# Splitting the output weights and making the first output product in the last heads turn of a two-layer attention kernel

## The chip, the cores and the metric

The kernel runs on the 8 cores of one Trainium2 chip. Each core computes 4 of the 32 batches and all cores run the same program. The time is the device time of the slowest core, in us. Before the change it is 1387.52 us, the median of three runs (1386.72 to 1389.13). Each core has five engines that run side by side, each with its own queue of instructions in a fixed order: TensorE (matmul; PE in the profile, and PEld its weight loads), VectorE (DVE), ScalarE (ACT), GpSimd (POOL) and SyncE (SP), which here issues all DMAs. An instruction waits on semaphores, and all behind it in its queue wait with it.

## The reference

x is (32, 128, 1024): 32 batches of 128 rows. Each of four blocks adds its result to x; `_layernorm` normalises rows.

```python
x = x + _L0_xattn_ref(_layernorm(x), ctx, ctx, Wq, Wk, Wv, Wo, bo, g)   # linear attention
x = x + _L0_ffn_ref(_layernorm(x), ...)     # top 8 of 256 slots, mixed, times a gate
x = x + _L1_xattn_ref(_layernorm(x), ctx, ctx, Wq, Wk, Wv, Wo)
x = x + _L1_ffn_ref(_layernorm(x), sign, scale)

# _L1_xattn_ref: 32 query heads of 32 columns, 8 key heads, each for 4 query heads
scores = jnp.einsum('bhqd,bhkd->bhqk', q, k) * scale
probs = jax.nn.softmax(scores, axis=-1)
out = jnp.einsum('bhqk,bhkd->bhqd', probs, v)
return out.transpose(0, 2, 1, 3).reshape(b, sq, DIM) @ Wo
# _L1_ffn_ref
return jnp.einsum('bsi,io->bso', x, sign) * jax.nn.softplus(scale)
```

All arithmetic is float32.

## The kernel before, in words

The program has three stages with a barrier between them. The first (`layer0_attention`, to about 1075 us) is the attention of layer 0; nothing in it changes. The second (`layer0_ffn_layer1_heads`) makes the mixture block of layer 0 and the heads of layer 1. The third (`layer1_out_and_ffn`) makes the output product of layer 1 and the last block.

Every large product is made from parts: `product` (L88) splits a float32 operand in a high part, rounded to fp32r, and a low part, the rest, and adds three matmuls: high by high, high by low, low by high. So each weight matrix and each left side must be split first: ACT casts the high part, and DVE (or POOL) subtracts it from the raw tile to get the low one. A product of a 128 x 1024 tile with a 1024 x 1024 matrix has 8 tiles t, 2 halves of 512 columns and 3 matmuls each, 48 in all.

**Second stage.** `schedule` (L1346) runs turns n = -2 to 4. In turn n, batch n is at its heads (`i`), n+1 at its queries and keys (`qk`), n+2 at its mixture (`ffn`), n+3 at its start (`first`), and n-1 (`before`) at its last values. Turn 3, the last heads turn, has only the heads of batch 3 and the end of batch 2; turn 4 only the end of batch 3. A turn has steps s = 0 to 9, and each engine's function `turn` says, by hand, what it issues in which step. The heads of a batch are 8 groups g of 4 query heads that share a key head. Per group: TensorE makes the scores in one of two PSUM banks (`score`), DVE takes each head's maximum, subtracts it into a buffer of `prob` (`less_max`), ACT takes the exponential (`exp_scores`), DVE sums it and inverts the sum (`invert_sum`), POOL multiplies (L1427), TensorE transposes (`turn_probs`, three steps later), ACT copies the result (`copy_probT`), and for every four groups TensorE multiplies with the values (`weigh_values`), ACT copies the result to `o` (`copy_out`) and SP stores it to `o_scratch` in DRAM. The tile `o` is there once, so `copy_out` waits for the store of the batch before. `score` for group g waits until DVE has taken group g-2 out of its bank.

In turn 3, SP first loads the output weights and then the sign weights of the last block, in 4 DMAs of 1 MB each (L1381), and only then stores `o` of batch 2 (L1388). A barrier ends the stage after the store of batch 3.

**Third stage.** SP loads attention outputs and x2 in turn, two buffers each. ACT first makes softplus of the scale (L2061, L2063), then splits the output of batch 0, casts the 8 tiles of the output weights, splits batch 1 and casts the 8 sign tiles. DVE subtracts behind it (L2111), and TensorE starts the output product of batch 0 tile by tile as the low parts come:

```python
for t in range(KT):
    if i.index == 0 and half == 0:
        pe.wait_ge(s_low, t + 1)
```

Then, per batch i: the sum x3 and its statistics (`add_o`, DVE), the norm's scalars (POOL, L1990 to L1996), the normalised tile h (ACT, L2078), 8 transposes (L2036), cast and subtraction of the turned tile (L2083, L2122), the product with the signs (48 matmuls) and the sum y (L2128). On TensorE the order of step i is: first half of output product i+1, transposes of i, second half of output product i+1, sign product of i.

## Time and profile before

| what | value |
|---|---|
| median of three runs | 1387.52 us |
| profiled execution | 1387.9 us; span 1386.1 us on its slowest core |
| spans of the 8 cores | 1373.9 to 1386.1 us |
| busy over the span | PE 92%, DVE 84%, POOL 72%, ACT 68% |
| second stage (from the table load at 1075.5 us) | to 1267.8 us |
| third stage | 1267.8 to 1386.1 us |

The span goes from the first to the last instruction of a core. "Busy" is the time in which an engine runs an instruction, with waits left out; a matmul's record is longer than the distance to the next one, since they overlap. A bracket behind a row of the time-ordered view gives the idle time of that engine just before and what ended it. The granted clock is TensorE's, 1.00 being 2.4 GHz.

### The profile page before, as it was taken

How to read it: one execution, taken by the hardware profiler on the slowest of the kernel's cores; microseconds unless marked ns; L12 is line 12 of the kernel's file. 1: busy time of each engine (PE TensorE's matmuls, PEld its weight loads, DVE VectorE, ACT ScalarE, POOL GpSimd, SP SyncE). 2: the span in 40 equal slices, each digit the busy share in tenths (PEclk: the TensorE clock that was granted, in tenths of full speed). 3: DMA queues.
4: the chain of work that ended last, by engine and by line, in shares of the span. 5: the costliest groups of instructions: out<-in, count | busy, mean ns of one | idle time of the engine just before them, and what ended most of it. 6: DMA issues, size and time to landing. Idle time of an engine off the chain costs nothing. (4 is left out here: it accounts for less than half of the span.)

```text
span 1386.1 us, 19408 instructions; the slowest of 8 cores (1373.9 to 1386.1 us)
## 1 busy us (share of the span) xinstructions
PE 1281.6 (92%) x6442; PEld 956.2 (69%) x6442; DVE 1158.7 (84%) x1575; ACT 942.5 (68%) x1562; POOL 995.1 (72%) x770
## 2 busy tenths in 40 slices
PE   4899999999999999999999999999898588874898
PEld 3577777777777777777777777777676466652686
DVE  4899999999999999999999999999853788974612
ACT  4587788787877887878778778787761456655310
POOL 2589999999999999999999989998962312222210
PEclk8899999999999999999999999999998699996999
DMA  5766565655655466556454565556611501154020
GB/s 137 137 141 148 152 140 129 129 120 112 136 118 107 111 130 124 123 113 137 116 106 111 130 128 119 115 129 132 144 51 42 182 31 39 38 184 166 0 76 31
DMA packets 166183, 156.57 MB, mean 113 GB/s; under 512 B 11842, under 2 KB 145796, under 8 KB 164804
## 3 DMA queue, kind: packets, MB, share of 16 engines
q1 hardware_dynamic: 166084, 155.33, 47.6%
q8 instruction: 52, 0.85, 0.3%
q14 instruction: 47, 0.39, 0.1%
HBM read 78.74 MB, written 9.44 MB: 64 GB/s over the span
## 5 line engine op out<-in xcount | busy, mean ns | idle before, releaser
L673 POOL TENSOR_TENSOR a_q_T_lo<-a_q_T_raw,a_q_T_hi 128x512 fp32r<-128x512 f32 x256 | 330.0, 1289 | 52.1 <-ACT a_q_T_raw L986 52.0
L756 PE MATMUL a_qT_and_c<-a_k_expT,a_ctxT 128*128 128x512 f32 x512 | 265.4, 600 | 2.8 <-issue 2.8
L665 POOL TENSOR_TENSOR a_q_sm<-a_q_sm,a_q_inv 128x1024 f32<-128x1024 f32 x128 | 243.8, 1905 | 8.6 <-DVE a_q_inv L1150 8.6
L985 ACT CAST a_q_T_hi<-a_qT_and_c 128x512 fp32r<-128x512 f32 x256 | 150.0, 586 | 94.1 <-PE a_qT_and_c L764 91.3
L764 PEld LDWEIGHTS a_qT_and_c<-a_ident,a_q_sm 128*128 128x128 f32 x1024 | 125.4, 144 | 67.6 <-issue 59.6
L971 ACT ACTIVATE a_k_exp<-a_k_bank,a_k_neg 128x1024 f32<-128x1024 f32 x126 | 141.5, 1123 | 42.3 <-DVE a_k_neg L1126 42.2
L1126 DVE TENSOR_REDUCE a_k_neg<-a_k_bank 128x1 f32<-128x1024 f32 x126 | 150.3, 1193 | 20.1 <-PE a_k_bank L92 20.1
L1146 DVE TENSOR_REDUCE a_q_sum<-a_q_sm 128x16 f32<-128x1024 f32 x128 | 153.8, 1202 | 13.1 <-ACT a_q_sm L976 13.1
L1140 DVE TENSOR_TENSOR a_q_sm<-a_q_wide,a_q_neg 128x1024 f32<-128x1024 f32 x128 | 156.8, 1225 | 4.4
L1137 DVE TENSOR_REDUCE a_q_neg<-a_q_wide 128x16 f32<-128x1024 f32 x128 | 150.6, 1176 | 10.6 <-PE a_q_wide L92 10.6
L764 PE MATMUL a_qT_and_c<-a_ident,a_q_sm 128*128 128x128 f32 x1024 | 155.2, 274 | 2.4 <-ACT a_q_T_raw L986 2.4
L1132 DVE STREAM_TRANSPOSE a_k_blocks<-a_k_exp 128x1024 f32<-128x1024 f32 x128 | 154.7, 1227 | 0.4
L986 ACT COPY a_q_T_raw<-a_qT_and_c 128x512 f32<-128x512 f32 x256 | 152.3, 595 | 0.0
L90 PE MATMUL a_k_bank<-a_ctx_hi,a_wkT_hi 128*128 128x512 f32 x252 | 130.4, 518 | 21.7 <-ACT a_k_exp L971 11.5
L976 ACT ACTIVATE a_q_sm<-a_q_sm 128x1024 f32<-128x1024 f32 x128 | 136.6, 1067 | 5.6 <-DVE a_q_sm L1140 5.6
L90 PE MATMUL a_q_wide<-a_wqT_hi,a_xn_hl_hi 128*128 128x512 f32 x256 | 112.1, 438 | 1.7 <-DVE a_q_sm L1140 1.7
L756 PEld LDWEIGHTS a_qT_and_c<-a_k_expT,a_ctxT 128*128 128x128 f32 x512 | 89.1, 189 | 21.8 <-issue 8.7
L92 PE MATMUL a_q_wide<-a_wqT_hi,a_xn_hl_lo 128*128 128x512 f32 x256 | 101.6, 397 | 0.0
L92 PE MATMUL a_k_bank<-a_ctx_hi,a_wkT_lo 128*128 128x512 f32 x252 | 101.2, 401 | 0.0
L91 PE MATMUL a_q_wide<-a_wqT_lo,a_xn_hl_hi 128*128 128x512 f32 x256 | 100.6, 393 | 0.0
L90 PE MATMUL a_o_bank<-a_q_T_hi,a_mix_hl_hi 128*128 128x512 f32 x256 | 100.2, 391 | 0.0
L92 PE MATMUL a_o_bank<-a_q_T_hi,a_mix_hl_lo 128*128 128x512 f32 x256 | 100.0, 391 | 0.0
(278 smaller groups left out, 2910.0 us busy)
## 6 DMA issues: line engine op xcount, KB each, us to landing
a_k_expT<-a_k_blocks SPq DMA_DIRECT2D x512, 128.0 KB, 3.3
a_ctx_raw<-in_ctx_dram SPq DMA_DIRECT2D x32, 512.0 KB, 7.4
a_x<-in_x_dram SPq DMA_DIRECT2D x32, 512.0 KB, 6.5
a_ctxT<-in_ctx_T_dram SPq DMA_DIRECT2D x32, 512.0 KB, 4.6
b_wq_raw<-in_L_xattn_Wq_dram SPq DMA_DIRECT2D x8, 512.0 KB, 9.7
wo_raw<-in_L_xattn_Wo_dram SPq DMA_DIRECT2D x4, 1024.0 KB, 10.8
sign_raw<-in_L_ffn_sign_dram SPq DMA_DIRECT2D x4, 1024.0 KB, 20.0
x_scratch<-a_o SPq DMA_DIRECT2D x4, 512.0 KB, 2.7
```

Source lines behind the costliest of these rows:

```text
L90: nc.tensor.matmul(out, lhs[0], rhs[0], start=first, stop=False)
L92: return nc.tensor.matmul(out, lhs[1], rhs[0], start=False, stop=last)
L665: nc.gpsimd.tensor_tensor(sm, sm, q_inv[n % 2][:, :].unsqueeze(2).to_broadcast([P, 2 * H0, D0]), ALU.mult).then_inc(q_normed, 1)
L673: nc.gpsimd.tensor_tensor(lo, raw, hi.bitcast(F32), ALU.subtract).then_inc(q_low, 1)
L756: nc.tensor.matmul(c_bank[:, :], ctxT[i % 2][:, m], k_expT[i % 2][:, m], start=(m == 0), stop=(m == KT - 1)).then_inc(c_step, 1)
L764: mm = nc.tensor.transpose(qT_bank[:, t * P:(t + 1) * P], q_sm[s // 2 % NPAIR][:, at:at + P], ident[:, :])
L986: nc.scalar.copy(raw, qT_bank[:, :]).then_inc(q_stored, 1)
L1126: nc.vector.tensor_reduce(k_neg[:, t:t + 1], key_bank(i, t)[:, :], AX.X, ALU.max, negate=True).then_inc(k_maxed, 1)
L1132: nc.vector.transpose(k_blocks[i % 2][:, :, t], k_exp[t % NKE][:, :].rearrange("p (b n) -> p b n", n=QUAD)).then_inc(k_turned, 1)
L1137: nc.vector.tensor_reduce(q_neg[n % 2][:, :], qv, AX.X, ALU.max, negate=True).then_inc(q_maxed, 1)
L1140: nc.vector.tensor_tensor(q_sm[n % NPAIR][:, :].rearrange("p (h d) -> p h d", d=D0), qv, q_neg[n % 2][:, :].unsqueeze(2).to_broadcast([P, ...
L1146: nc.vector.tensor_reduce(q_sum[n % 2][:, :], q_sm[n % NPAIR][:, :].rearrange("p (h d) -> p h d", d=D0), AX.X, ALU.add).then_inc(q_summed, 1)
```

## The change

- **Output weights.** In turn 3 ACT casts and DVE subtracts the 8 tiles of the output weights, in steps 4 to 9 (`WO_SPLIT_AT`). The weights' high part, two high and low output tiles and two raw output tiles get their places already in the second stage.
- **Output product 0.** In turn 3, between its first two and last two weight loads, SP loads the outputs of batches 0 and 1. ACT casts them in steps 2 and 6, POOL subtracts behind groups 3 and 7, and TensorE makes the whole output product of batch 0 in steps 6 to 9 (`WO_USED_AT`), in a PSUM tile that the third stage keeps. The sign loads now stand behind the store of `o`.
- **Even groups.** The maximum is taken negated. For even g, ACT takes the exponential straight from the scores in PSUM, one head (128 columns) at a time, with the maximum as its bias and the sum as a second output; DVE's subtraction and sum remain for odd g alone. The next score in an even bank waits for the exponential. The scale of the scores is put into the copy of q.
- **Two output tiles.** `o` is there twice; `copy_out` waits for the store of two batches ago.
- **Third stage.** TensorE begins with output product 1; after the transposes of batch 0 comes product 2 whole, around those of batch 1 product 3, and no output product around those of batches 2 and 3. Two PSUM tiles alternate for the output product. ACT casts the sign weights, splits batch 2 after the fourth, and makes softplus after the eighth, ahead of the first h. DVE's steps of softplus stand behind the sign subtractions.

The diff without its unchanged lines, and without the hunks on tile places and the loads of the third stage (eight columns of indentation are taken off):

```diff
@@ -40,6 +40,8 @@
+WO_SPLIT_AT = {4: (0,), 5: (1,), 6: (2,), 7: (3,), 8: (4, 5), 9: (6, 7)}
+WO_USED_AT = {6: (0,), 7: (1,), 8: (2, 3), 9: (4, 5, 6, 7)}
@@ -1376,16 +1384,24 @@
-            for name, tile, loaded in zip(("L1_xattn_Wo", "L1_ffn_sign"), next_raw, next_loaded):
-                for n in range(0, KT, 2):
-                    sp.dma_start(tile[:, n:n + 2], w[name][:, n:n + 2]).then_inc(loaded, 16)
+            need(sp, x2_made, i, 1)
+            for n in range(KT // 2):
+                if n == 2:
+                    for b in range(2):
+                        need(sp, o_out, Batch(b), 1)
+                        sp.dma_start(f.out_raw[b][:, :, :].rearrange("p t c -> p (t c)"),
+                                     o_dram[b]).then_inc(next_loaded[0], 16)
+                sp.dma_start(next_raw[0][:, 2 * n:2 * n + 2], w["L1_xattn_Wo"][:, 2 * n:2 * n + 2]).then_inc(s_raw[n], 16)
-            sp.dma_start(o_dram[before.index], o_sb[:, :, :].rearrange("p a b -> p (a b)")).then_inc(o_out.sems[before.odd], 16)
+            sp.dma_start(o_dram[before.index], o_sb[before.odd][:, :, :].rearrange("p a b -> p (a b)")).then_inc(o_out.sems[before.odd], 16)
+        if i is not None and i.index == OWN - 1:
+            for n in range(0, KT, 2):
+                sp.dma_start(next_raw[1][:, n:n + 2], w["L1_ffn_sign"][:, n:n + 2]).then_inc(next_loaded[1], 16)
@@ -1416,6 +1432,11 @@
+    def low_out(b):
+        pool.wait_ge(f.uq_high_made, 3 + b)
+        (hi, lo), raw = f.out_hl[b], f.out_raw[b]
+        nc.gpsimd.tensor_tensor(lo[:, :, :], raw[:, :, :], hi[:, :, :].bitcast(F32), ALU.subtract).then_inc(f.uq_low_made, 1)
     def start(eng, i):
@@ -1426,6 +1447,8 @@
+                if i.index == OWN - 1 and g in (3, 7):
+                    low_out(g // 4)
@@ -1489,10 +1512,10 @@
-        if g >= 2:
-            need(pe, s_less, i, g - 1)
+        if g % 2 == 0:
+            need(pe, s_exped, i if g >= 2 else i.before(1), (g - 1) % NG)
-            need(pe, s_less, i.before(1), NG - 1 + g)
+            need(pe, s_less, i if g >= 2 else i.before(1), (g - 1) // 2 if g >= 2 else NG // 2)
@@ -1521,6 +1544,16 @@
+    def project_out(t):
+        if t == 0:
+            need(pe, x2_made, Batch(OWN - 1), 1)
+            pe.wait_ge(f.uq_low_made, 3)
+        pe.wait_ge(s_wq_low, KT + t + 1)
+        for half in range(2):
+            cols = slice(half * HALF, (half + 1) * HALF)
+            product(nc, wide[:, cols], [m[:, t] for m in f.out_hl[0]], [f.wo_hi[:, t, cols], wq[0][:, t, cols]],
+                    t == 0, t == KT - 1)
     def start(eng, i):
@@ -1563,6 +1596,9 @@
+            if i is not None and i.index == OWN - 1:
+                for n in WO_USED_AT.get(s, ()):
+                    project_out(n)
@@ -1624,7 +1660,7 @@
     def copy_q(i, half):
-        nc.scalar.copy(q[:, half * HALF:(half + 1) * HALF], q_bank[half][:, :]).then_inc(q_copied.sem, 1)
+        nc.scalar.mul(q[:, half * HALF:(half + 1) * HALF], q_bank[half][:, :], float(D1) ** -0.5).then_inc(q_copied.sem, 1)
     def high_qT(i):
@@ -1634,8 +1670,18 @@
     def exp_scores(i, g):
-        need(act, s_less, i, g + 1)
-        nc.scalar.activation(prob[:, g % 4], prob[:, g % 4], ACT.Exp, scale=float(D1) ** -0.5).then_inc(s_exped.sem, 1)
+        if g % 2:
+            need(act, s_less, i, (g + 1) // 2)
+            nc.scalar.activation(prob[:, g % 4], prob[:, g % 4], ACT.Exp).then_inc(s_exped.sem, 1)
+            return
+        need(act, s_maxed, i, g + 1)
+        need(act, p_turned, i if g >= 4 else i.before(1), (g - 3) % NG)
+        need(act, s_inverted, i if g >= 2 else i.before(1), (g - 1) % NG)
+        for r in range(REP):
+            part = slice(r * P, (r + 1) * P)
+            op = nc.scalar.activation(prob[:, g % 4, part], score_bank[g % 2][:, part], ACT.Exp,
+                                      bias=s_max[g % 2][:, r:r + 1], accum_out=s_sum[g % 2][:, r:r + 1])
+        op.then_inc(s_exped.sem, 1)
     def copy_probT(i, g):
@@ -1647,8 +1693,17 @@
     def copy_out(i, n):
-        need(act, o_out, i.before(1), 1)
-        nc.scalar.copy(o_sb[:, n], out_bank[:, :]).then_inc(o_copied.sem, 1)
+        need(act, o_out, i.before(2), 1)
+        nc.scalar.copy(o_sb[i.odd][:, n], out_bank[:, :]).then_inc(o_copied.sem, 1)
+    def high_wo(n):
+        act.wait_ge(s_raw[n // 2], 16 * 3)
+        need(act, q_ready, Batch(OWN - 1), 2)
+        nc.scalar.copy(f.wo_hi[:, n], next_raw[0][:, n]).then_inc(s_wq_high, 1)
+    def high_out(b):
+        act.wait_ge(next_loaded[0], 16 * 2)
+        nc.scalar.copy(f.out_hl[b][0][:, :, :], f.out_raw[b][:, :, :]).then_inc(f.uq_high_made, 1)
     def start(eng, i):
@@ -1669,6 +1724,11 @@
+            if i is not None and i.index == OWN - 1:
+                for n in WO_SPLIT_AT.get(s, ()):
+                    high_wo(n)
+                if s in (2, 6):
+                    high_out(s // 4)
@@ -1802,8 +1862,12 @@
     def less_max(i, g):
+        if g % 2 == 0:
+            need(dve, s_exped, i if g >= 2 else i.before(1), (g - 1) % NG)
-        nc.vector.tensor_reduce(s_max[g % 2][:, :], sv, AX.X, ALU.max).then_inc(s_maxed.sem, 1)
+        nc.vector.tensor_reduce(s_max[g % 2][:, :], sv, AX.X, ALU.max, negate=True).then_inc(s_maxed.sem, 1)
+        if g % 2 == 0:
+            return
@@ -1811,16 +1875,22 @@
-                                ALU.subtract).then_inc(s_less.sem, 1)
+                                ALU.add).then_inc(s_less.sem, 1)
     def invert_sum(i, g):
-        nc.vector.tensor_reduce(s_sum[g % 2][:, :], prob[:, g % 4].rearrange("p (r k) -> p r k", r=REP),
-                                AX.X, ALU.add).then_inc(s_summed.sem, 1)
-        need(dve, s_summed, i, g + 1)
+        if g % 2:
+            nc.vector.tensor_reduce(s_sum[g % 2][:, :], prob[:, g % 4].rearrange("p (r k) -> p r k", r=REP),
+                                    AX.X, ALU.add).then_inc(s_summed.sem, 1)
+            need(dve, s_summed, i, (g + 1) // 2)
+    def low_wo(n):
+        dve.wait_ge(s_wq_high, KT + n + 1)
+        nc.vector.tensor_tensor(wq[0][:, n], next_raw[0][:, n], f.wo_hi[:, n].bitcast(F32),
+                                ALU.subtract).then_inc(s_wq_low, 1)
     def start(eng, i):
@@ -1833,6 +1903,9 @@
+            if i is not None and i.index == OWN - 1:
+                for n in WO_SPLIT_AT.get(s, ()):
+                    low_wo(n)
@@ -1978,11 +2056,9 @@
     def split_o(i):
-        need(pool, o_high, i, 1)
-        need(pool, o_in, i, 1)
-        need(pool, o_ready, i.before(2), 1)
-        nc.gpsimd.tensor_tensor(o_hl[i.odd][1][:, :, :].rearrange("p t c -> p (t c)"), o_in_sb[i.odd][:, :],
-                                o_hl[i.odd][0][:, :, :].rearrange("p t c -> p (t c)").bitcast(F32), ALU.subtract).then_inc(o_low.sem, 1)
+        need(pool, o_high, i.before(2), 1)
+        hi, lo = o_hl[i.odd]
+        nc.gpsimd.tensor_tensor(lo[:, :, :], o_raw[i.odd][:, :, :], hi[:, :, :].bitcast(F32), ALU.subtract).then_inc(o_low.sem, 1)
     def norm(i):
@@ -1996,13 +2072,12 @@
     def fill(eng, i):
-        split_o(i)
-        split_o(i.after())
+        split_o(Batch(2))
     def step(eng, i, nxt):
-        if nxt is not None and nxt.index < OWN - 1:
-            split_o(nxt.after())
+        if i.index == 0:
+            split_o(Batch(3))
@@ -2012,38 +2087,39 @@
     def out_proj(i, half):
-            need(pe, o_low, i, 1)
-            need(pe, x3_made, i.before(1), 1)
+            need(pe, o_low, i.before(2), 1)
+            need(pe, x3_made, i.before(2), 1)
-            if i.index == 0 and half == 0:
-                pe.wait_ge(s_low, t + 1)
-            mm = product(nc, o_wide[:, cols], [m[:, t] for m in o_hl[i.odd]], [m[:, t, cols] for m in wo],
+            mm = product(nc, o_wide[i.odd][:, cols], [m[:, t] for m in o_hl[i.odd]], [m[:, t, cols] for m in wo],
     def fill(eng, i):
-        out_proj(i, 0)
-        out_proj(i, 1)
+        out_proj(Batch(1), 0)
+        out_proj(Batch(1), 1)
     def step(eng, i, nxt):
-        if nxt is not None:
-            out_proj(nxt, 0)
+        later = nxt.after() if nxt is not None and nxt.index < OWN - 1 else None
+        if later is not None and i.index > 0:
+            out_proj(later, 0)
-        if nxt is not None:
-            out_proj(nxt, 1)
-        if i.index == 0:
-            pe.wait_ge(s_low, 2 * KT)
+        if later is not None and i.index == 0:
+            out_proj(later, 0)
+        if later is not None:
+            out_proj(later, 1)
+                if i.index == 0 and half == 0:
+                    pe.wait_ge(s_low, t + 1)
@@ -2053,21 +2129,21 @@
 def _(act):
     def split_o(i):
-        need(act, o_in, i, 1)
-        need(act, o_ready, i.before(2), 1)
-        nc.scalar.copy(o_hl[i.odd][0][:, :, :].rearrange("p t c -> p (t c)"), o_in_sb[i.odd][:, :]).then_inc(o_high.sem, 1)
-    act.wait_ge(s_soft_dve, 2)
-    nc.scalar.activation(soft[:, 2:3], soft[:, 1:2], ACT.Exp, scale=-1.0).then_inc(s_soft_act, 1)
-    act.wait_ge(s_soft_act, 1)
-    nc.scalar.activation(soft[:, 3:4], soft[:, 2:3], ACT.Ln, bias=1.0).then_inc(s_soft_act, 1)
-    split_o(Batch(0))
-    for loaded, raw, (high, low) in zip(weights_loaded, weights_raw, (wo, sign)):
-        act.wait_ge(loaded, 16 * KT // 2)
-        for n in range(KT):
-            nc.scalar.copy(high[:, n], raw[:, n]).then_inc(s_high, 1)
-        if high is wo[0]:
-            split_o(Batch(1))
+        need(act, o_in, i.before(2), 1)
+        nc.scalar.copy(o_hl[i.odd][0][:, :, :], o_raw[i.odd][:, :, :]).then_inc(o_high.sem, 1)
+    def softplus():
+        act.wait_ge(s_soft_dve, 2)
+        nc.scalar.activation(soft[:, 2:3], soft[:, 1:2], ACT.Exp, scale=-1.0).then_inc(s_soft_act, 1)
+        act.wait_ge(s_soft_act, 1)
+        nc.scalar.activation(soft[:, 3:4], soft[:, 2:3], ACT.Ln, bias=1.0).then_inc(s_soft_act, 1)
+    act.wait_ge(weights_loaded[1], 16 * KT // 2)
+    for n in range(KT):
+        if n == KT // 2:
+            split_o(Batch(2))
+        nc.scalar.copy(sign[0][:, n], weights_raw[1][:, n]).then_inc(s_high, 1)
+    softplus()
     def fill(eng, i):
@@ -2076,8 +2152,8 @@
-        if nxt is not None and nxt.index < OWN - 1:
-            split_o(nxt.after())
+        if i.index == 0:
+            split_o(Batch(3))
@@ -2099,20 +2175,19 @@
+    for n in range(KT):
+        dve.wait_ge(s_high, n + 1)
+        high, low = (m[:, n] for m in sign)
+        nc.vector.tensor_tensor(low, weights_raw[1][:, n], high.bitcast(F32), ALU.subtract).then_inc(s_low, 1)
+        if n == 2:
+            add_o(Batch(0))
-    for n in range(2 * KT):
-        dve.wait_ge(s_high, n + 1)
-        high, low = (m[:, n % KT] for m in (wo if n < KT else sign))
-        nc.vector.tensor_tensor(low, weights_raw[n // KT][:, n % KT], high.bitcast(F32), ALU.subtract).then_inc(s_low, 1)
-        if n == 2 * KT - 4:
-            add_o(Batch(0))
-    dve.wait_ge(s_low, 2 * KT)
     def fill(eng, i):
```

## Rows read from the trace of the kernel before

**Rows 1.** Busy time by stretch (us; busy and count of PE, PEld, DVE, ACT, POOL; clock; DMA)
```profile
1166.00:1201.20 35.20, 31.43 (x163) 22.65 (x162) 33.15 (x72) 19.46 (x39) 9.49 (x12) 0.97 0.07 23
...
1238.60:1267.80 29.20, 15.71 (x74) 7.52 (x74) 16.54 (x32) 10.74 (x19) 8.31 (x8) 0.82 0.56 212
1267.80:1303.80 36.00, 21.10 (x72) 15.21 (x72) 25.01 (x24) 20.10 (x23) 9.22 (x11) 0.77 0.21 73
```

**Rows 2.** Chain that ended last, last stage: start, duration (us), what
```profile
1268.22 4.92 DMA c_o<-o_scratch
...
1275.19 12.74 DVE wide_weights L2111 x8
...
1289.62 0.43 PE c_o_wide L90
...
1303.83 1.09 PE c_t_wide L2036 x8
...
1367.15 0.89 PE c_t_wide L2036 x8
...
1370.39 0.50 PE c_s_wide L90
...
1381.71 1.28 DVE c_y L2128
```

**Rows 3.** Instructions in order of time, edges of the last heads turn: start, duration, what
```profile
1238.63 0.69 DVE L1806 TENSOR_REDUCE b_s_max<-b_score 128x4 f32<-128x512 f32 x1
...
1264.09 0.59 ACT L1651 COPY b_o<-b_out 128x512 f32<-128x512 f32 x1 [2.05 <-PE b_out L1520]
...
1267.83 0.34 SPq L1950 DMA_DIRECT2D c_soft<-in_L_ffn_scale_dram  x1
```

**Rows 4.** Instructions in order of time, start of the last stage
```profile
1270.99 1.28 ACT L2063 ACT_TABLE_LOAD   x1
...
1274.12 7.67 ACT L2068 CAST c_wo_hi<-wo_raw 128x1024 fp32r<-128x1024 f32 x8
1274.36 2.35 POOL L1984 TENSOR_TENSOR c_o_hl_lo<-c_o,c_o_hl_hi 128x1024 fp32r<-128x1024 f32 x1 [5.48 <-ACT c_o_hl_hi L2058]
```

**Rows 5.** Tile wo_raw: duration min/median/max in ns, first and last start; its landing
```profile
L2111 DVE TENSOR_TENSOR wide_weights<-wo_raw,c_wo_hi x8: 1211/1212/3400, 1275.2 to 1286.7; 128x1024 fp32r<-128x1024 f32 x8
L1381 SPq DMA_DIRECT2D wo_raw<-in_L_xattn_Wo_dram x4: 332/430/1849, 1226.2 to 1227.5; - x4
...
DMA to landing us min/median/max: 6.1/10.8/15.2
```

**Rows 6.** Instructions of DVE in order of time, one group of the last heads turn
```profile
1247.00 0.69 DVE L1812 TENSOR_TENSOR b_prob<-b_score,b_s_max 128x512 f32<-128x512 f32 x1
1247.61 0.68 DVE L1818 TENSOR_REDUCE b_s_sum<-b_prob 128x4 f32<-128x512 f32 x1
1248.32 0.18 DVE L1823 RECIPROCAL b_s_inv<-b_s_sum 128x4 f32<-128x4 f32 x1
1248.42 0.66 DVE L1806 TENSOR_REDUCE b_s_max<-b_score 128x4 f32<-128x512 f32 x1
```

**Rows 7.** Instructions in order of time: ACT and POOL rows used as prices
```profile
500.57 0.20 ACT L971 ACTIVATION_READ_ACCUMULATOR a_k_exp<-a_k_bank,a_k_neg 128x1 f32 x1
...
501.61 1.18 ACT L1001 ACTIVATE a_mix_hl_raw<-a_o_bank,a_k_inv 128x128 f32<-128x128 f32 x4
...
1248.58 1.04 POOL L1427 TENSOR_TENSOR b_prob<-b_prob,b_s_inv 128x512 f32<-128x512 f32 x1 [1.07 <-DVE b_s_inv L1823]
...
1255.62 0.63 ACT L1638 ACTIVATE b_prob<-b_prob 128x512 f32<-128x512 f32 x1
```

**Rows 8.** Instructions in order of time, second half of turn 1
```profile
1189.92 2.79 DVE L1751 TENSOR_TENSOR b_k_diag_lo<-b_out,b_k_diag_hi 32x512 fp32r<-32x512 f32 x4 [0.60 <-ACT b_k_diag_hi L1620]
...
1195.02 1.98 PE L226 MATMUL a_k_bank<-ffn_wvuT,b_mixT 64*128 64x512 f32 x4
...
1199.25 1.28 DVE L1793 SCALAR_TENSOR_TENSOR b_x<-a_k_bank,b_gate,a_xn_hl_raw 128x1024 f32<-128x1024 f32 x1
```

49 lines of the change are left out of this document (29 added, 20 removed).

## The prediction

> **What bounds the kernel now.** I read four views in this order: the busy time by stretch, the chain of waits of the last stage, the instructions in order of time at a few places, and single lines for prices. The table by stretch [rows 1] shows three regimes. In a heads turn that also carries the query and mixture work (35.2 us), DVE is busy 33.15 us and TensorE 31.43: both nearly full, ACT only 19.46. In the last heads turn and its tail (29.2 us) nothing is full. In the first 36.0 us of the last stage TensorE works 21.1 us, partly at the lower clock (granted 0.77); after that the chain runs on TensorE with one short break. So time can be won before the first transposition of the last stage and in the last heads turn, and behind that only by taking TensorE work away.
>
> The chain [rows 2] says what fills those 36 us: the load of the first attention output (4.92 us), then eight subtractions for the low half of the output weights (12.74), then the first output product at half clock (0.43 us a matmul; later 48 of them take 11.3, from 1370.39 to 1381.71, 0.235 each), then the norm, and the transposes start at 1303.83. I call the last stage's start T0: 1267.83 [rows 3]. The first transposition is at T0+36.0, the last product ends at T0+113.9, the span at T0+118.3.
>
> **Part 1, the last stage.** The change takes out of it 8 casts on ACT, 8 subtractions on DVE, one output product of 48 matmuls, and the splits of two output tiles. What it now does, from T0:
>
> - TensorE starts the second output product at T0+1.0, as soon as the identity is made. 48 matmuls at 0.235 are 11.3; after the idle boundary the first 7 or 8 take 0.43, 1.5 us more. It ends at about 13.8.
> - ACT casts the sign weights (0.96 apart, 7.67 for eight [rows 4]) and splits an output tile after the fourth. DVE subtracts behind it: three lows of 1.21 [rows 5] by 4.9, then the sum, statistics and aggregate of batch 0 (the x2 load, 4.92 us like the chain's, is just there) to 8.0, then five lows. POOL's split of that output tile (2.35 [rows 4]) runs from 6.9 to 9.3 and holds the first of these five until then. The lows end at 15.3.
> - Softplus stands in ACT's queue ahead of the first normalised tile and waits for DVE's scalar steps, which stand behind the lows. Two scalar steps on DVE to 15.7, then Exp, the table load of 1.28 [rows 4] and Ln: 17.4. The norm on POOL is ready at 12.9 and waits. The tile is one more activation of 1024 columns, like the casts but with a scale per row; I take 1.25: 18.7. Transposes start at T0+18.8 against 36.0, after 5 us of TensorE idleness.
> - From there: transposes 1.09 (1.75 at half clock) [rows 2], output product 2 with its first four matmuls slow (12.0), then ffn 0, product 3 and ffn 1 (11.3 each), their transposes 0.9. Before, an output product lay between the transposes of batch 2 and its ffn product and hid the cast and subtraction of the turned tile; now that product is one batch earlier, and batch 2 shows the stall that batch 3 already has, from 1368.04 to 1370.39, 2.35 us [rows 2]. The sum with two such stalls: 75.7 against 77.9 before.
>
> The last product ends at 18.8 + 75.7 = T0+94.5 against 113.9: **19.3 us less** from T0 to the end (99.0 for 118.3). Bounds: if the load is late or POOL and DVE collide twice, the first transposes come 2.4 later (17 gained); if softplus does not hold the first tile, they come 4.5 sooner, right behind the norm (24 gained).
>
> **Part 2, the even groups in four turns.** DVE drops, for an even group, the subtraction and the sum: 0.61 from subtraction to sum and 0.71 from sum to reciprocal in steady pace [rows 6], 1.32 a group, 5.3 a turn. ACT gets four exponentials of 128 columns with an accumulator read for one of 512 columns (0.63 [rows 7]). The trace has no such exponential. Nearest rows [rows 7]: four 128-column activations from PSUM with a scale per row take 1.18, which is the lower bound; with an accumulator read (0.20) behind each, and nothing of it hidden, 1.98 is the upper one. I take the middle, 1.57, as such a read begins before its activation has ended: about 1.0 more than now. Score g+2 of an even group now waits for this exponential, not for the subtraction: 0.9 us later per link, but TensorE runs a full step ahead of DVE there.
>
> What does it save in the first three turns? A turn of 35.2 us has TensorE at 31.43, so at most 3.8. At its end, the key subtraction of DVE waits for ACT's cast (0.60 [rows 8]), which waits for TensorE's key transposition: DVE can be 1.4 earlier there. Behind it lie one even group's 1.32, the gates, and the sum of the mixture (L1793 at 1199.25), which with 1.32 + 1.4 less could start at 1196.5 but waits for TensorE's value product (1195.02 + 1.98 [rows 8]). That makes 2.1; ACT's longer first exponential delays the query copy by 0.3. I take 1.8 for each of turns 0 and 1. In turn 2 TensorE has no gap in its middle and only the end gains, about half of 1.32: 0.7. **4.3 us** in all; bounds 6.5 gained and, if ACT's queue lengthens things, 1.5 lost.
>
> **Part 3, the last heads turn.** Here 8 casts (0.96), 8 subtractions, two output-tile casts and 48 matmuls are added. I count from the first maximum (1238.63 [rows 3]); before, T0 is at 29.2. Today DVE sets the pace, 2.11 a group [rows 6]. The added waits tie the engines in a ring: in steps 4 to 7 ACT's weight cast stands behind the exponential and the copy, DVE's weight subtraction stands behind nothing but that cast and ahead of the next maximum, and the next exponential needs that maximum. Nothing on either queue can pass. Steps 0 to 3 take the ACT pace (1.57, 0.6, copies of 0.6, the tile cast 1.0): maximum 4 at 6.8, exponential 4 and a copy to 9.7, cast 0 to 10.8, subtraction 0 to 12.0. Then the ring: odd step (subtraction and exponential 0.6, copy 0.5, cast 1.0, low 1.2, maximum 0.7, two hand-overs) about 4.1 to 4.7, even step (exponential 1.6, cast 1.0, low 1.2, maximum and subtraction 1.3) about 5.2. Subtractions 1, 2, 3 end near 17.7, 22.3, 27.0. The last four come back to back, as casts 4 to 7 are done by 31.6: with 27.8 for the last reciprocal and 4 x 1.21 they end at 32.7 without disturbance.
>
> The price of POOL: one row shows a weight subtraction of 3.40 beside the median 1.21, where a POOL subtraction of 2.35 ran (1274.36) [rows 4, 5]: 2.2 for a meeting. Here low_out(0) still has 1.0 to run at subtraction 0 (already 13.0 then), and low_out(1) falls into the last four: 1.0 + 2.2. So the last subtraction ends at 34.9, its matmuls at 36.2, then turn 0.6, copy 0.6, value product 1.1, copy 0.6: 39.2, and 3.15 to T0 as before (1264.68 to 1267.83 [rows 3]): 42.4. **13.2 us more.** Without meetings the product itself ends at 34.5 and it is 10.5; with TensorE at half clock throughout, rival B, 20.8. The Trainium skill, SBUF — State Buffer, section "Who interferes with whom", says that a VectorE instruction with two SBUF inputs and a GpSimd instruction that reads SBUF shut each other out for a whole instruction. By that rule the normalisation of group 7 (1.04 [rows 7]) costs another 1.0, and the slip would be 14.2 instead of 13.2. The trace agrees with the rule in the row of 3.40.
>
> The output loads: their 3 MB lie in front in the queue; the four weight loads of 1 MB each were issued from 1226.2 and landed in 6.1 to 15.2 us [rows 5], and the issue stays 12.4 before the first maximum, so the tiles are there by 2.7 at the latest, and the cast of tile 0 comes at 5.6. Cover 3 us; past it, each us is one us of turn. The sign loads, now behind the output store, have 4 MB and 30 us. The second output tile removes the wait of the copy for the store; the turn is built anew, so nothing more is counted.
>
> **The sum.** -19.3 - 4.3 + 13.2 = -10.4. The profiled execution took 1387.9 (span 1386.1, 1.8 around); the median of the runs is 1387.52. So 1387.5 - 10.4 = 1377.
>
> **The rivals.**
>
> A, a larger gain, 1370: the subtractions meet no POOL work, so turn 3 slips by 10.5 only, and softplus does not hold the first tile (ready at 14.2 instead of 18.7, 4.5 us): -23.8 + 10.5 - 4.3 = -17.6. For it: the norm is ready at 12.9. Against: ACT's queue is in order. 0.22.
>
> B, the ring runs with TensorE at 1.2 GHz: the tail stretch now is granted 0.82 with long gaps [rows 1], and 48 matmuls at 0.43 are 20.6. They stand ahead of the turns in TensorE's queue: tiles 2 and 3 end at 31.2, tiles 4 to 7 at 42.6, T0 at 50.0, slip 20.8: -19.3 + 20.8 - 4.3 = -2.8, 1385, just at the edge of no change. Against: 24 matmuls come nearly unbroken at the end. 0.14.
>
> C, slower: ACT becomes the bound of turns 0 to 2. Twelve longer exponentials, 1.04 each, stand in front of key casts and copies, and if all of it is on the path it is 12.5 with the 4.3 gone: -19.3 + 13.2 + 12.5 = +6.4, 1394. It decides from 6.1 us lost in these turns, half of that price. For it: the mixture copy stands behind exponential 6. Against: ACT is busy 19.46 of 35.2 and would be at 23.7. 0.11.
>
> **The numbers.** Forecast 0.53 (its own range 1373 to 1381), A 0.22, B 0.14, C 0.11. A measurement here tells about 0.2%, 2.8 us, from no change. Faster: the forecast, A and half of B, 0.80 with a little taken off for what I have not seen; same 0.08, from B; slower 0.12. The range goes from 1369 (A and a little more) to 1385.5 (half of B).
>
> **What would show it.** T0 near 1276.7; T0 to the end 99 us; first transposes 18.8 after T0, held by softplus on ACT; two stalls of 2.35 instead of one; in the last turn, DVE idle before each weight subtraction, waiting for ACT, and some subtractions over 2 us beside POOL; even exponentials 0.39 apart; turns 0 and 1 near 33.4 us. I am wrong if T0 comes later than 1291 or turns 0 to 2 grow.

## The result, and the profile after

The changed kernel takes 1379.88 us in the median, the kernel before, run beside it, 1387.15: the ratio is 0.9945, with a 95% interval of 0.9930 to 0.9959. Medians here and below leave out the slow executions, in which the cores of one die or both show a lower granted clock (one of four here, 1417.57). The profiled execution took 1379.91 us, with a span of 1378.1 on its slowest core, core 1. The forecast was 1377.0, with a range of 1369 to 1385.5.

To see where the time went I cut the trace of every core at the same events: the stores of the rows of x by SP (one at the end of each heads turn's mixture), the stores of the attention outputs, the first DMA issue of the last stage (T0), the end. The table gives means over the eight cores in us. "Last turn" here begins at the store of the third attention output, a few us before the first maximum from which the prediction counts, which doesn't matter for a difference.

| stretch | before | after | difference | forecast |
|---|---|---|---|---|
| up to the second x store | 1115.95 | 1116.20 | +0.2 | 0 |
| turn 0 | 40.12 | 37.45 | -2.7 | -1.8 |
| turn 1 | 40.71 | 38.21 | -2.5 | -1.8 |
| turn 2 | 39.50 | 39.98 | +0.5 | -0.7 |
| last turn, to T0 | 26.05 | 40.67 | +14.6 | +13.2 |
| T0 to the end | 117.37 | 101.98 | -15.4 | -19.3 |
| mean span | 1379.69 | 1374.47 | -5.2 | -10.4 |

The last stage gives 15.4 back and the last heads turn takes 14.6: the move of the weights is worth almost nothing, and nearly the whole gain is that of the even groups in turns 0 and 1. The time is that of the slowest core, and that one was 6.4 above the mean in the profiled run of before and 3.6 after, of which 3.6 and 3.1 lie ahead of the second x store, where nothing changes; so the two profiled executions differ by 8.0 (1387.9 to 1379.91). This pair is also a little unkind to the change: over the 27 executions of before that ran beside the experiments and the three of after, the mean spans are 1380.2 and 1373.8, 6.4 less.

The chain of waits of the last stage after (start, duration, what), the answer to [rows 2]; T0 is 1276.27 on this core:

```profile
1277.13 6.06 DMA b_out_raw<-o_scratch
...
1283.21 1.06 ACT b_out_hi L2133
...
1285.24 6.16 DVE wide_weights L2181 x4
...
1291.92 1.28 ACT L2139
...
1294.61 1.97 PE c_t_wide L2110 x8
1296.58 0.43 PE a_k_bank L92
...
1343.06 0.89 PE c_t_wide L2110 x8
...
1346.29 0.50 PE c_s_wide L92
...
1357.59 0.89 PE c_t_wide L2110 x8
...
1360.82 0.50 PE c_s_wide L92
...
1361.80 0.43 PE c_s_wide L92
...
1373.73 1.28 DVE c_y L2203
```

On this core, core 1, the transposes start at T0+18.3 (before, on core 5: T0+36.0), held by ACT's table load and the tile behind it. Two stalls follow (transposes at 1343.06 and 1357.59, 2.34 us each to the next product), where [rows 2] has one. At 1361.80 a matmul takes 0.43 again: the last product has lost the clock, which it had not before.

The last heads turn of core 1, instructions in order of time, DVE and POOL (start, duration, engine, line, operation; the bracket is idle time ahead and what ended it). The first maximum is at 1232.22:

```profile
1236.20 0.69 DVE L1868 TENSOR_REDUCE b_s_max<-b_score 128x4 f32<-128x512 f32 x1 [1.53 <-PE b_score L94]
...
1244.56 1.72 DVE L1892 TENSOR_TENSOR wide_weights<-wo_raw,b_wo_hi 128x1024 fp32r<-128x1024 f32 x1 [2.81 <-ACT b_wo_hi L1702]
...
1249.72 1.23 DVE L1892 TENSOR_TENSOR wide_weights<-wo_raw,b_wo_hi 128x1024 fp32r<-128x1024 f32 x1 [2.04 <-ACT b_wo_hi L1702]
...
1254.06 1.23 DVE L1892 TENSOR_TENSOR wide_weights<-wo_raw,b_wo_hi 128x1024 fp32r<-128x1024 f32 x1 [1.71 <-ACT b_wo_hi L1702]
...
1258.73 1.23 DVE L1892 TENSOR_TENSOR wide_weights<-wo_raw,b_wo_hi 128x1024 fp32r<-128x1024 f32 x1 [2.04 <-ACT b_wo_hi L1702]
...
1260.68 3.18 DVE L1892 TENSOR_TENSOR wide_weights<-wo_raw,b_wo_hi 128x1024 fp32r<-128x1024 f32 x2
...
1264.91 3.43 DVE L1892 TENSOR_TENSOR wide_weights<-wo_raw,b_wo_hi 128x1024 fp32r<-128x1024 f32 x2 [1.06 <-ACT b_wo_hi L1702]
```

```profile
1260.85 1.93 POOL L1448 TENSOR_TENSOR b_prob<-b_prob,b_s_inv 128x512 f32<-128x512 f32 x1 [3.03 <-DVE b_s_inv L1888]
1262.74 3.39 POOL L1438 TENSOR_TENSOR b_out_lo<-b_out_raw,b_out_hi 128x1024 fp32r<-128x1024 f32 x1
```

DVE sits idle before every one of the first four weight subtractions until ACT's cast is done: the ring of waits between the two queues that the prediction describes. The last two rows are POOL's, beside the last four subtractions: 1.93 where [rows 7] has 1.04, and 3.39 where [rows 4] has 2.35.

Busy time by stretch, turn 1 from one mixture sum to the next: busy us and count of TensorE, its weight loads, DVE, ACT and POOL, then the granted clock. First before, on its slowest core, then after:

```profile
1158.37:1199.25 40.88, 36.38 (x191) 27.06 (x190) 36.30 (x78) 22.80 (x46) 11.85 (x14) 0.96 0.09 33
```

```profile
1155.40:1193.46 38.06, 34.37 (x191) 25.77 (x190) 30.41 (x69) 26.37 (x74) 11.92 (x13) 1.00 0.10 36
1232.22:1276.27 44.05, 30.74 (x122) 19.98 (x122) 23.25 (x32) 23.55 (x57) 14.89 (x10) 0.81 0.45 168
```

DVE loses 6 us of work and ACT gains 3.6 (5.3 and 4.2 in the forecast). But TensorE, with the same 191 matmuls, is busy 2.0 us less: its clock is 1.00 instead of 0.96. The second row is the last turn from the first maximum to T0: 44.05 us.

### The profile page after: what moved, and what is told of

Read it like the earlier page. It is cut to its first block and busy times, and to the rows that moved or that the text cites. A ratio compares the mean times of both kernels' runs of the same rounds, so it can differ in the third digit from the quotient of the medians.

```text
span 1378.1 us, 19502 instructions; the slowest of 8 cores (1369.2 to 1378.1 us)
## 1 busy us (share of the span) xinstructions
PE 1280.6 (93%) x6442; PEld 958.5 (70%) x6442; DVE 1132.0 (82%) x1543; ACT 957.5 (69%) x1674; POOL 997.2 (72%) x770
```

## The experiments

All runs are compared with the kernel before on the same chip. Stage lengths are means over the eight cores, cut as in the table above.

**Even groups alone.** Before, with only the change of the even groups (exponential from the scores with four accumulator reads, no DVE subtraction and sum). In outline:

```diff
- need(act, s_less, i, ...)            # every group
+ if g % 2: ... one exponential of the difference, as before
+ else: four activations of 128 columns, bias=s_max, accum_out=s_sum
```

> The kernel before with the even groups on ACT and nothing else of the change. Mean over the 8 cores, from store to store: turn 0 (second to third x2 store) 40.1 before and 37.5 with the whole change; turn 1 40.7 and 38.2. Theory (DVE was the bound of these turns): 37.5 and 38.2 here too, turn 2 and the last heads turn within 1 us of before (39.5 and 26.1), last stage 117.4 as before; the time 5 us lower, 1382. Rival (ACT's longer exponentials give it back in the turns without mixture work): turn 2 or the last turn 2 us longer or more, the time within 2 us of before.

Measured: 1384.59, ratio 0.9977 (0.9965 to 0.9989). Turns 0 and 1 are 37.48 and 38.02, the last turn 26.94, the last stage 118.09; mean span 1376.70, 3.0 less. The two turns hold the whole gain, and it is the same as in the full change. Turn 2 is 39.79 against 39.50: nothing gained there, as in the full change. The median missed the expected 1382 by 2.6, by small losses of 0.3 to 0.9 in turn 2 and behind; two cores start their last product at half clock here, none before.

**All but the even groups.**

> The changed kernel with the even groups back on DVE; the rest of the change stays. Theory: turns 0 and 1 return to 40.1 and 40.7; the last heads turn (store of batch 2 to the start of the last stage, 26.1 before and 40.7 changed) is 39 to 40, since in its ring of waits an even group loses 1.0 of exponential on ACT and gains 0.6 of subtraction on DVE; last stage 102; the time about 1384. Rival (the longer exponentials are what makes the last turn long): the last turn falls to 36 or less, and the time is as with the whole change or lower.

Measured: 1385.69, ratio 0.9982 (0.9972 to 0.9993). Turns 0 and 1 are back at 40.14 and 40.62. The last turn is 41.79, the last stage 101.79: 15.7 lost and 15.6 gained, a mean span 0.4 under before. So the moved weights alone are worth next to nothing, 0.4 us in the stages and 0.2% in the median, and the turn without the even groups is longer by 1.1, where the theory had it 39 to 40: the longer exponential is not what stretches the last turn.

**The ring opened.** DVE's weight subtraction n is put one step behind ACT's cast n; ACT's order is as in the change.

```diff
+ WO_LOW_AT = {5: (0,), 6: (1,), 7: (2,), 8: (3,), 9: (4, 5, 6, 7)}
- for n in WO_SPLIT_AT.get(s, ()):  low_wo(n)     # DVE
+ for n in WO_LOW_AT.get(s, ()):    low_wo(n)
```

> The changed kernel with each of DVE's weight subtractions 0 to 3 issued one step later (steps 5 to 8; 4 to 7 in step 9), so that the next maximum no longer stands behind a cast; the work is the same. Theory (the ring of waits between ACT and DVE makes the last heads turn long): last heads turn 40.7 to 34.5, between 33 and 36, DVE's waits for the casts of 2 us each gone, last subtraction 6 us earlier; the time 1374. Rival (the amount of work on ACT, some 26 us, sets the turn): 39 or more, the time within 2 us of the changed kernel.

Measured: 1372.89, ratio 0.9894 (0.9868 to 0.9920); the last turn is 33.66, 7.0 less. DVE in order of time on core 1, first maximum at 1224.19:

```profile
1234.73 2.15 DVE L1893 TENSOR_TENSOR wide_weights<-wo_raw,b_wo_hi 128x1024 fp32r<-128x1024 f32 x1 [1.01 <-ACT b_wo_hi L1703]
...
1238.20 1.19 DVE L1893 TENSOR_TENSOR wide_weights<-wo_raw,b_wo_hi 128x1024 fp32r<-128x1024 f32 x1
...
1240.72 1.19 DVE L1893 TENSOR_TENSOR wide_weights<-wo_raw,b_wo_hi 128x1024 fp32r<-128x1024 f32 x1
...
1243.38 8.40 DVE L1893 TENSOR_TENSOR wide_weights<-wo_raw,b_wo_hi 128x1024 fp32r<-128x1024 f32 x5 [0.53 <-ACT b_wo_hi L1703]
```

The first five subtractions now end 2.5 to 3.4 us apart, and of the waits 1.01 and 0.53 are left. Nothing else was moved, so the ring is shown to cost 7 us. The clock moves with it, and how much of the 7 us is clock is not separated: on the three cores of either kernel whose first subtraction ends 12.7 us after the first maximum, T0 still comes at 42.7 and at 36.0, 6.7 apart. On core 1 the same 122 matmuls, from the first maximum to T0, are busy 24.18 us at a granted clock of 0.99, where the change has 30.74 at 0.81:

```profile
1224.19:1260.57 36.38, 24.18 (x122) 15.77 (x122) 24.16 (x32) 23.61 (x58) 16.80 (x11) 0.99 0.53 169
```

**The output tiles split early.** ACT's two casts of the output tiles go to steps 0 and 2 (from 2 and 6), POOL's subtractions behind groups 0 and 2 (from 3 and 7).

```diff
- if s in (2, 6): high_out(s // 4)        # ACT
+ if s in (0, 2): high_out(s // 2)
- if ... g in (3, 7): low_out(g // 4)     # POOL
+ if ... g in (0, 2): low_out(g // 2)
```

> The two output tiles are split at steps 0 and 2 of the last heads turn by ACT and behind groups 0 and 2 by POOL (in the changed kernel steps 2 and 6 and groups 3 and 7), so that POOL's two subtractions end before DVE's first weight subtraction. Theory (a weight subtraction that meets a POOL subtraction of two SBUF inputs takes 3.2 to 3.4 instead of 1.2, and the ring pays for it): from the store of the second last output to the last stage's start 40.7 becomes 37.5 us, no weight subtraction over 2 us except the one beside group 7's normalisation. Rival (the ring of hand-overs alone sets the length, the collisions lie in slack): 40 to 41 us. If the extra cast at step 0 is on the path: up to 1 us more.

Measured: 1380.05, ratio 0.9947 (0.9929 to 0.9964): no different from the change in time; the mean span is 1372.62 against 1374.47. The last turn is 37.97, 2.7 less, but 0.8 of that is my cut: the store at its start now stands behind the earlier cast (turn 2 is 40.75 against 39.98). From the first maximum to T0, which has no such shift, the change takes 43.40 and this run 41.65: 1.75 less, half of the theory's 3.2. On core 1 no subtraction but the one beside group 7's normalisation is long (ns, shortest, median, longest):

```profile
L1892 DVE TENSOR_TENSOR wide_weights<-wo_raw,b_wo_hi x8: 1196/1226/2064, 1245.7 to 1267.7; 128x1024 fp32r<-128x1024 f32 x8
```

On this core part of it is lost again: the last two subtractions now wait 2.01 us for ACT's casts instead of 1.06. These casts stand behind a copy that waits 2.27 us for TensorE in the change, and end 33.6 after the first maximum. Where no such wait comes in either kernel and the first subtraction ends by 12.7 (cores 2, 4 and 7 of the change, 3 and 7 of this run), T0 goes from 42.7 to 40.4: there the two meetings are worth 2.3.

**The stalls filled.** Nine matmuls without use stand between the transposes and the sign product of batches 2 and 3, so that TensorE does not idle in the two stalls. Cut short:

```diff
+ if later is None:
+     for n in range(9): nc.tensor.matmul(o_wide[0][:, 0:HALF], ...)
  need(pe, hT_low, i, 1)
```

> The changed kernel with 9 extra matmuls of 512 columns on TensorE between the transposes and the sign product of batches 2 and 3, where it waits 2.35 us; their results go to a PSUM tile that nobody reads any more. In the changed kernel the last product starts with matmuls 0.43 apart for 3 us (1.6 us lost), which it did not before the change. Theory (two waits close together let the clock fall): the last product runs at 0.23 from its start, last stage 102.0 to 100.4. Rival (the clock fell for another reason): the 0.43 stay and the stage is 102 or longer.

Measured: 1378.29, ratio 0.9930 (0.9905 to 0.9956); the last stage is 99.44 instead of 101.98, 2.5 less (1.6 expected). Of these, 0.9 lie ahead of the third batch's transposes, where the edit does nothing, and 1.6 behind them (35.23 to 33.61). The last two products run at 0.23 on all eight cores. So work of no use makes the stage shorter: what was lost there is clock, not waiting.

**One stall covered.** The halves of output product 3 are shared out. In outline:

```diff
  # TensorE, step i: transposes of i, then
- if i.index == 0: out_proj(batch 2, half 0)
- out_proj(i + 2, half 1)                  # and half 0 of i + 2 ahead of the transposes
+ if i.index == 0: out_proj(batch 2, both halves)
+ elif i.index < 3: out_proj(batch 3, half i.index - 1)
```

> The halves of output product 3 are put behind the transposes of batches 1 and 2 (in the changed kernel both stand behind those of batch 1), so that each of the batches 1 and 2 has half an output product, 5.6 us, beside the cast and subtraction of its turned tile. Only batch 3 keeps its stall of 2.35 us. Theory (the stage lost one stall, and the last product ran 9 matmuls at 0.43 us because two stalls stand 14 us apart): from the last stage's start to the end 102.0 becomes 98.0 us (2.35 and 1.6 less), the last product at 0.23 us throughout; the time near 1376. Rival (the low clock of the last product comes from its own stall): 99.6, with rows of 0.43 after it as now. Second rival (the second stall was hidden anyway): 102.0.

Measured: 1380.12, ratio 0.9945 (0.9927 to 0.9963); the last stage is 99.02, 3.0 less. That lies between theory and rival, but the rows decide for the rival: on 7 of 8 cores the last product still starts with six or more matmuls at 0.43, although the stall is the only one. My theory that it takes two close stalls to lose the clock falls: one is enough. Busy time by stretch on core 1, the stall, the slow matmuls, the rest:

```profile
1357.90:1361.60 3.70, 1.34 (x9) 1.09 (x8) 2.51 (x2) 1.01 (x1) 0.00 (x0) 0.92 0.35 142
1361.90:1364.50 2.60, 2.60 (x7) 2.02 (x7) 0.00 (x0) 0.00 (x0) 0.00 (x0) 0.51 0.00 0
1364.50:1373.90 9.40, 9.39 (x41) 7.35 (x40) 0.00 (x0) 0.00 (x0) 0.00 (x0) 1.00 0.00 0
```

**Softplus late.** ACT's softplus stands behind the copy of the first turned tile, DVE's last scalar step behind its low half.

> ACT's softplus (its exponential, the table load of 1.28 us and the logarithm) is moved from ahead of the first normalised tile to behind the copy of that tile's transposes, and the last scalar step of DVE behind the low half of the turned tile. Theory (softplus and its table load stand between the lows and the first tile): first transposes 1.9 us earlier, from the last stage's start to the end 100.1 instead of 102.0. Rival 1 (the prediction's rival A: the norm was ready and softplus alone held it): 4.5 us earlier, 97.5. Rival 2 (the normalisation on POOL or the next wait behind it ends as late as softplus did): no change, 102.0.

Measured: 1378.02, ratio 0.9927 (0.9911 to 0.9944); the last stage is 97.03, 5.0 less. The number would fit the first rival; the rows say otherwise. The first transposes start at T0+16.57 in the mean, against 18.50: 1.9 earlier, as the theory has it. The other 3 us are clock: on core 1, with TensorE idle for 1.58 us ahead of the transposes instead of 3.44, they take 1.09 instead of 1.97, and the next product has no matmul at 0.43 on seven cores (after: 7 to 9 on each). And now the norm holds the tile. ACT's row, and POOL's of batch 0:

```profile
1283.19 1.24 ACT L2152 ACTIVATE c_h<-c_x,c_ln 128x1024 f32<-128x1024 f32 x1 [3.72 <-POOL c_ln L2072]
```

```profile
1275.83 2.78 POOL L2061 TENSOR_TENSOR b_out_lo<-b_out_raw,b_out_hi 128x1024 fp32r<-128x1024 f32 x1 [6.79 <-ACT b_out_hi L2133]
1278.58 1.17 POOL L2066 TENSOR_TENSOR c_ln<-c_ln_mv,c_consts 128x1 f32<-128x1 f32 x1
1279.83 1.42 POOL L2068 TENSOR_TENSOR c_ln<-c_ln,c_consts 128x1 f32<-128x1 f32 x1
1281.33 0.70 POOL L2070 TENSOR_TENSOR c_ln<-c_ln_mv,c_consts 128x1 f32<-128x1 f32 x1
1282.10 1.06 POOL L2072 TENSOR_TENSOR c_ln<-c_ln 128x1 f32<-128x1 f32 x1
```

**All four.** The ring opened, the tiles early, the stall covered, softplus late.

> Together: DVE's weight subtractions one step behind ACT's casts (as in the run where this was done alone, turn of 33.7 instead of 40.7 us), the output tiles split early, half an output product behind the transposes of batches 1 and 2, softplus late. Theory (the parts are independent, as each acts in another wait): last heads turn 32 to 34 us, last stage 96 to 97 us, the mean of the cores' spans 12 to 14 us under that of the changed kernel, time near 1367. Rival (the waits replace each other: what one part frees, the next wait in line takes): last heads turn 34 or more, last stage 99 or more, time 1371 or more.

Measured: 1366.11, ratio 0.9845 (0.9823 to 0.9866). The last turn is 31.38 (35.06 from the first maximum to T0), the last stage 94.12, both below what was expected. The parts add up: 43.40 less 7.0 (36.40 in the run with the ring opened) and 1.75 is 34.65, and 101.98 less 3.0 and 5.0 is 94.0. What one edit frees is not taken by another wait, but for 0.4.

**The norm ahead of the split**, on top of the four: POOL's normalisation of batch 0 before its split of the output tile. In outline:

```diff
- def fill(eng, i): split_o(Batch(2))
  def step(eng, i, nxt):
      norm(i)
+     if i.index == 0: split_o(Batch(2))
```

> The kernel with all four edits, and POOL's normalisation of batch 0 ahead of its split of the output tile instead of behind it. In the changed kernel the statistics are ready at 7.3 us from the last stage's start, the norm starts only at 10.6, behind the split, and its four one-column instructions take 4.6 us, as DVE's weight subtractions run beside them; it ends at 15.2, while the prediction had it ready at 12.9. Theory (with softplus gone from in front, the norm holds the first transposes, and POOL's queue is one half of its lateness): the norm ends 3 us earlier, the first transposes start at 14.9 instead of 16.6, where the output product before them on TensorE ends; from the last stage's start to the end 94.1 becomes 92.4. Rival (the split beside the subtractions now slows them, or the norm waits beside the subtractions just as long): 94 or more.

Measured: 1362.18, ratio 0.9817 (0.9796 to 0.9838); the last stage is 91.37, 2.8 less. The transposes start at T0+13.8 in the mean, right behind the output product, which ends earlier than I had said (14.9).

**The norm first and undisturbed.** As well, DVE waits with its last five subtractions until that norm is done.

```diff
  if n == 2:
      add_o(Batch(0))
+     need(dve, ln_rs, Batch(0), 4)
```

> As the run before, and DVE waits with its last five weight subtractions until the norm of batch 0 is done, so that the norm's four one-column instructions have POOL and DVE to themselves. Theory (they are slow because DVE's two-input subtractions run beside them; where nothing runs beside them, in the later batches, the four take 1.3 instead of 4.6 us): norm done near 8.9 us from the last stage's start, the subtractions end 1 to 2 us later than now, first transposes at 14.9 or just ahead, the stage 92.4 as in the run before, since TensorE's product then ends last. Rival (one-column POOL instructions take this long in the first batch anyway): the norm's duration stays over 4 us. Second rival (the delayed subtractions hold the sign product): the stage 94 or more.

Measured: 1360.21, ratio 0.9803 (0.9787 to 0.9818); the last stage is 90.63. POOL's rows of batch 0:

```profile
1267.62 0.19 POOL L2067 TENSOR_TENSOR c_ln<-c_ln_mv,c_consts 128x1 f32<-128x1 f32 x1 [6.38 <-DVE c_ln_mv L2177]
1267.89 0.55 POOL L2069 TENSOR_TENSOR c_ln<-c_ln,c_consts 128x1 f32<-128x1 f32 x1
...
1268.79 0.19 POOL L2073 TENSOR_TENSOR c_ln<-c_ln 128x1 f32<-128x1 f32 x1
```

The four take 1.4 us in all, 3.5 in the run before this one and 4.6 in the change, so the subtractions beside them were the cause. The stage gains another 0.7, which I can't tell from the spread of the clock; the mean span is the same in both runs. This kernel is 1.4% faster than the changed one and 2.0% faster than the one before.

## Why the prediction came out as it did

The sum was -10.4; the median moved by -7.3 and the mean span of the profiled pair by -5.2. The two large terms had the right mechanism and a wrong size, for which TensorE's clock is the main reason. The third, the turns, came out near its size by luck.

**Turns 0 to 2: -4.3 forecast, -4.7 measured, but not in the way I said.** Turns 0 and 1 gave 2.7 and 2.5, not 1.8 each, and turn 2 gave nothing. (The 35.2 us that the prediction calls a turn are a stretch of turn 1; from store to store a turn takes 40 to 41.) The step that failed in turns 0 and 1 is that the gain ends at TensorE's value product, which I left at its old time and took TensorE's 31.4 us of work as fixed. The product itself comes earlier: counted from the x store it ends at 35.1 instead of 36.6 in turn 0 and at 35.9 instead of 37.1 in turn 1, and the mixture sum starts 1.0 behind it instead of 2.2 (means over the cores). In turn 0 the clock has no part in this: up to the product it is 1.00 on all cores, before and after. In turn 1 it has: on the seven cores that keep 1.00 TensorE is busy 33.1 us up to the product and the turn takes 38.0, on the eighth, core 3, 34.7 and 39.6; before, it is busy 34.8 in the mean. The low clock of before starts behind a gap. At the end of turn 0, on all cores, TensorE idles 1.9 us behind the last group, waiting for ACT's copy, which waits for DVE; after that its granted clock is half, into turn 1. The same gap at the end of turn 1 of before, TensorE's row and then busy time by us:

```profile
1198.89 0.30 PE L1506 MATMUL b_turn<-b_ident,b_prob 128*128 128x128 f32 x1 [1.90 <-ACT b_probT L1646]
```

```profile
1197.00:1198.00 1.00, 0.00 (x0) 0.00 (x0) 1.00 (x2) 0.35 (x1) 0.00 (x0) 1.00 0.00 0
1198.00:1199.00 1.00, 0.10 (x1) 0.14 (x2) 0.96 (x3) 1.00 (x3) 0.50 (x1) 1.00 0.00 0
1199.00:1200.00 1.00, 1.00 (x7) 1.00 (x8) 0.93 (x2) 0.92 (x3) 1.00 (x2) 0.57 0.03 8
1200.00:1201.00 1.00, 1.00 (x6) 0.71 (x6) 1.00 (x2) 0.73 (x2) 0.54 (x1) 0.50 0.00 0
```

With a faster DVE that gap is 0.6 to 0.7 and the clock stays at 1.00 through turn 0 on all cores and through turn 1 on seven (on core 3 it falls 11.5 us into the turn). The lower clock was already in the rows of before (0.97 in [rows 1]) and I didn't price it. DVE's own gain partly goes into waiting: ahead of the key subtraction it now idles 2.62 us where [rows 8] has 0.60:

```profile
1184.73 2.79 DVE L1811 TENSOR_TENSOR b_k_diag_lo<-b_out,b_k_diag_hi 32x512 fp32r<-32x512 f32 x4 [2.62 <-ACT b_k_diag_hi L1656]
```

In turn 2 the step that failed is "In turn 2 TensorE has no gap in its middle". It has one, 5.4 us into the turn, where it waits for ACT's normalised tile: 0.8 to 1.6 us before, 2.13 with the change. Behind it the clock is at half on one core before and on seven after. Those seven take 40.1 to 40.2 us for the turn; the eighth, core 7, keeps 1.00 there and takes 38.77, which is the 0.7 less that I had forecast. TensorE's row on core 4, then the busy time of the same stretch on core 4 and on core 7:

```profile
1200.13 1.27 PE L1475 MATMUL b_q<-b_ident,a_o 128*128 128x128 f32 x8 [2.13 <-ACT a_o L1631]
```

```profile
1200.96:1203.76 2.80, 2.80 (x12) 0.75 (x11) 2.04 (x4) 2.71 (x11) 0.00 (x0) 0.50 0.00 0
1199.40:1202.20 2.80, 2.69 (x16) 1.50 (x9) 2.04 (x6) 2.80 (x10) 0.00 (x0) 1.00 0.25 72
```

The cores of the change and of the five runs with the even groups whose stores stand at the same place (48 in all) part in the same way: 38.8 on the ten that keep the clock there, 40.0 to 41.5 on the others.

**The exponential.** I took 1.57 for four pieces between 1.18 and 1.98. They come 0.35 apart (the last begins at 1233.99 and the next instruction at 1234.34), 1.39 in all: the read of the accumulator begins before its activation ends, as I had assumed, and is hidden further.

```profile
1232.95 0.37 ACT L1682 ACTIVATE b_prob<-b_score,b_s_max 128x128 f32<-128x128 f32 x1 [1.57 <-DVE b_s_max L1868]
1233.21 0.19 ACT L1682 ACTIVATION_READ_ACCUMULATOR b_prob<-b_score,b_s_max 128x1 f32 x1
1233.31 0.36 ACT L1682 ACTIVATE b_prob<-b_score,b_s_max 128x128 f32<-128x128 f32 x1
...
1234.34 0.60 ACT L1697 COPY b_o<-b_out 128x512 f32<-128x512 f32 x1
```

**The last turn: +13.2 forecast, +14.6 measured.** The ring is as forecast and shown by the run that opens it. On three cores (2, 4 and 7) its steps also come when I said: the first four subtractions end 12.7, 17.3, 21.7 and 26.3 us after the first maximum, forecast 13.0, 17.7, 22.3 and 27.0, the last ends at 34.7 (34.9), and T0 follows at 42.6 to 42.7 (42.4). On core 1, shown above, the first four end at 14.1, 18.7, 23.1 and 27.7: the pace is right, and the start is 1.0 late. That is the step "TensorE runs a full step ahead of DVE there": it doesn't. The third maximum, at 1236.20, waits 1.53 us for the scores, 0.84 on core 2, as these wait for the longer exponential; and on core 1 they run at half clock. Busy time of the ten us behind the first maximum and of three us under the output product, core 1 and then core 2:

```profile
1232.30:1242.10 9.80, 8.37 (x24) 4.80 (x25) 6.36 (x13) 6.51 (x24) 3.40 (x4) 0.50 1.00 372
1259.30:1262.40 3.10, 3.10 (x9) 2.24 (x8) 3.06 (x5) 1.78 (x2) 1.55 (x1) 0.50 0.00 0
```

```profile
1232.40:1242.20 9.80, 6.12 (x31) 3.72 (x32) 6.43 (x13) 8.23 (x31) 4.73 (x5) 1.00 0.96 329
1259.40:1262.50 3.10, 2.94 (x15) 2.05 (x13) 3.10 (x3) 2.04 (x4) 2.90 (x2) 1.00 0.00 0
```

The second stretch is the other step that failed. There five cores run the output product at half clock, the turn of the probabilities behind it comes late, ACT's copy waits 2.27 us for it, and casts 4 to 7 "done by 31.6" end at 32.9 to 33.6 (31.0 on the other three), so the last four subtractions do not come back to back. The last subtraction ends at 36.1 on core 1, and T0 follows at 44.05; in the mean it is 43.4. The rest of the miss is the base: before, T0 stood 28.6 after the first maximum in the mean, and 29.2 on the core that I read.

For the meetings with POOL I had taken 3.2; moving the two splits out of the way gave 1.75, and 2.3 on the cores where the casts hold nothing up. The rule of the Trainium skill, SBUF — State Buffer, section "Who interferes with whom", by which group 7's normalisation costs another 1.0 and the slip is 14.2 has its meeting in the rows: that normalisation takes 1.93 instead of 1.04, and a subtraction beside it 2.06. That its 14.2 lies nearer to 14.6 than my 13.2 proves nothing, since the meetings as a whole cost less than either sum has and the clock made up for it.

My cover for the loads was wrongly worked out: they were issued to 1224 and landed within 16.3, so the last may be there only at 1240.3, 8 us after the first maximum and not 2.7. The first cast comes at 1243.44 and waits for none.

**The last stage: -19.3 forecast, -15.4 measured.** The first transposes came at T0+18.3 to 18.9 as forecast (18.8), held by softplus, and both stalls are there. The step that failed is the sum behind them, 75.7: on core 1 it is 79.1 from the transposes' start at 1294.61 to the end of the last product at 1373.7. The terms were wrongly added: as the prediction prints them, with 11.3 for each of five products, they make 77.65, and with the 11.0 that a product without a stall takes they make 76.8. The other 2.3 us are clock: nine slow matmuls in the output product where I had four, transposes of 1.97 and not 1.75, and seven or eight slow matmuls in a later product, which the prediction did not have at all. The last 0.9 of the gap is that the stage took 118.3 on the core I read and 117.4 in the mean.

**The rivals.** A had the first tile not held by softplus, with the norm ready at T0+12.9. Softplus did hold it, and the norm was ready only at 15.2 (it starts behind POOL's split and runs beside DVE's subtractions), so taking softplus away gives 1.9 and not 4.5. Nearly the 24 us of that bound come only with the norm moved too (117.4 to 91.4 is 26.0, of which 3.0 is the covered stall). A's slip of 10.5 also does not follow from its own 34.5 for the product: with the 6.2 from there to T0 it is 11.5. B's half clock came in part: granted 0.86 over the last turn in the mean. On five cores it holds the turns behind the output product, as B has it, but with the late start it costs 0.6 to 1.4 us, not the 7.6 of B. C did not come: ACT is busy 26.4 us of 38.1 in turn 1, and the turn is shorter.

## What to carry to other kernels

Work moved into an idle stretch costs what its queues make of it: here it cost 14.6 us, half of it because each of the first four subtractions stood in DVE's order directly behind the cast that it waits for and ahead of what the next cast waits for; one step of distance gave 7.0 us back. Before pricing an engine's work as fixed, look at the granted clock of the stretch, core by core: a shorter wait on another engine can make the same matmuls faster, and a longer one took the whole gain of turn 2. When an edit is worth nothing in the sum, run its halves alone: here one half brought the whole gain and the other lost as much as it won.
